# Attention and expert layer on one core: the denominators of odd query tiles taken from the second pass, and the four projection matmuls of a block issued in one step

### What does this kernel compute?

```python
def reference(x, W_attn, W_out, b_out, ...):          # x: (4, 1024, 256) f32
    h = layernorm(x)
    q, k, v = split(h @ W_attn)                       # 16 query heads of 16, 4 key heads of 16, 4 value heads of 64
    q, k = rope(q), rope(k)
    scores = einsum('bkgqd,bkld->bkgql', q, k) / 4    # 1024 keys for each query
    probs = softmax(scores, axis=-1)
    ctx = einsum('bkgql,bkle->bkgqe', probs, v)       # 16 heads x 64 = 1024 wide
    x = x + ctx @ W_out + b_out
    x = x + experts(layernorm(x))                     # small top-2 expert layer, a stage of its own
```

### What does the change do?

The first pass's units alternate: even ones do as before; odd ones (query tiles 1 and 3 of each head) do only their maximum, and no `sum_exp`. Their `lnden` stays zero, so that their `probabilities` come out unnormalized. GpSimd adds up these probabilities of the odd tiles over the 8 key steps (2 heads x 256 queries in each of 128 partitions, 7 additions a block). In step 1 of the next block two matmuls with a matrix of ones (`sum_keys`) add them up over the partitions, VectorE takes the reciprocal of the 256 columns (`invert`), and in step 3 GpSimd multiplies the odd tiles of the stored context by it (`divide`). The four projection matmuls of a block are all issued in step 5 rather than one in each of steps 1, 2, 4 and 6; they wait for the divided context. After the last block `sum_keys`, `invert` and `divide` run once more, ahead of the last projections.

```diff
+        key_sums = sb("key_sums", [P, 2, 2, HT // 2])
+        inverse = sb("inverse", [P, 2, HT // 2])
+        ones = sb("ones", [P, DV])
...
+                nc.vector.memset(ones[:, :], 1.0).then_inc(consts, 1)
+                nc.vector.memset(lnden[:, :, :], 0.0).then_inc(consts, 1)
...
-            at_ln, at_neg, at_proj, at_add = 1, 2, (1, 2, 4, 6), 7
+            at_ln, at_neg, at_sum, at_divide, at_proj, at_add = 1, 2, 1, 3, {5: (0, 1, 2, 3)}, 7
             def unit(j):
                 return j // TPB, j % TPB // QUAD, j % QUAD, bank_s1 + 2 * (j % 2)
+            def summed(j):
+                return j % 2 == 0
+            def sums(j):
+                return j // 2 + 1
+            def odd_tiles(a):
+                return a.rearrange("p (a e q) -> p a e q", e=2, q=P)[:, :, 1, :]
...
-                for k in range(4):
-                    set_rstd(pool, k, k % 2)
+                def divide(pb):
+                    rows = odd_tiles(ctx_t[:, pb % (2 * QUAD), :])
+                    pool.wait_ge(b_ctx, pb + 1)
+                    pool.wait_ge(b_inv, pb + 1)
+                    nc.gpsimd.tensor_tensor(rows, rows, inverse[:, pb % 2, :].rearrange("p (a q) -> p a q", q=P),
+                                            ALU.mult).then_inc(b_norm, 1)
+                for n in range(UNITS):
+                    pb, kt = n // TPB, n % TPB
+                    new = probs[:, n % RING, :, :].rearrange("p h (a e q) -> p h a e q", e=2, q=P)[:, :, :, 1, :]
+                    total = key_sums[:, pb % 2, :, :].rearrange("p h (a q) -> p h a q", q=P)
+                    if kt == 1:
+                        old = probs[:, (n - 1) % RING, :, :].rearrange("p h (a e q) -> p h a e q", e=2, q=P)[:, :, :, 1, :]
+                        pool.wait_ge(b_exp2, n + 1)
+                        if pb >= 2:
+                            pool.wait_ge(b_den, pb - 1)
+                        nc.gpsimd.tensor_tensor(total, old, new, ALU.add).then_inc(b_sum, 1)
+                    if kt > 1:
+                        pool.wait_ge(b_exp2, n + 1)
+                        pool.wait_ge(b_sum, (TPB - 1) * pb + kt - 1)
+                        nc.gpsimd.tensor_tensor(total, total, new, ALU.add).then_inc(b_sum, 1)
+                    if kt == at_divide and pb > 0:
+                        divide(pb - 1)
+                    if n in (UNITS - 13, UNITS - 9, UNITS - 5, UNITS - 2):
+                        k = (UNITS - 13, UNITS - 9, UNITS - 5, UNITS - 2).index(n)
+                        set_rstd(pool, k, k % 2)
+                divide(BLOCKS - 1)
...
                     if j >= 2:
-                        pe.wait_ge(b_exp1, j - 1)
+                        if summed(j - 2):
+                            pe.wait_ge(b_exp1, sums(j - 2))
+                        else:
+                            pe.wait_ge(b_max, j - 1)
                     for k in range(2):
...
+                def sum_keys(pb):
+                    pe.wait_ge(b_sum, (TPB - 1) * (pb + 1))
+                    if pb >= QUAD:
+                        pe.wait_ge(b_added, pb - QUAD + 1)
+                    if pb > 0:
+                        pe.wait_ge(b_inv, pb)
+                    for h in range(2):
+                        mm = nc.tensor.matmul(ps[h * DV:(h + 1) * DV, bank_misc, D:2 * D], ones[:, :],
+                                              key_sums[:, pb % 2, h, :], start=True, stop=True)
+                    mm.then_inc(b_den, 1)
                 def project(pb, part):
                     quad, pairs, tile = projection(pb)
                     if part == 0:
-                        pe.wait_ge(b_ctx, QUAD * (quad + 1))
+                        pe.wait_ge(b_norm, QUAD * quad + QUAD - 1)
+                        pe.wait_ge(b_inv, min(pb, BLOCKS))
                         if pb > QUAD:
                             pe.wait_ge(b_added, pb - QUAD)
+                    if part == QUAD - 1:
+                        pe.wait_ge(b_norm, QUAD * quad + QUAD)
...
+                    if kt == at_sum and pb > 0:
+                        sum_keys(pb - 1)
                     if kt in at_proj and pb >= QUAD:
-                        project(pb, at_proj.index(kt))
+                        for part in at_proj[kt]:
+                            project(pb, part)
                     context(n)
...
+                sum_keys(BLOCKS - 1)
...
                 def log_sum(pb):
-                    act.wait_ge(b_exp1, TPB * (pb + 1))
-                    nc.scalar.activation(lnden[:, pb % 2, :], den[:, pb % 4, :], ACT.Ln).then_inc(b_ln, 1)
+                    even = [a.rearrange("p (u e) -> p u e", e=2)[:, :, 0] for a in (lnden[:, pb % 2, :], den[:, pb % 4, :])]
+                    act.wait_ge(b_exp1, sums(TPB * pb + TPB - 1))
+                    nc.scalar.activation(even[0], even[1], ACT.Ln).then_inc(b_ln, 1)
                 def probabilities(n):
@@ -762,17 +838,19 @@
                     if n >= RING:
                         act.wait_ge(b_pv, n - RING + 1)
+                        act.wait_ge(b_sum, (TPB - 1) * ((n - RING) // TPB) + max((n - RING) % TPB, 1))
                     nc.scalar.activation(probs[:, n % RING, :, :], ps[:, bank_s2:bank_s2 + 2, :],
                                          ACT.Exp).then_inc(b_exp2, 1)
-                for j in range(LEAD - 1):
+                for j in range(0, LEAD - 1, 2):
                     sum_exp(j)
                     if j == TPB:
                         log_sum(0)
                 for n in range(UNITS):
                     pb, kt = n // TPB, n % TPB
                     probabilities(n)
-                    if n + LEAD - 1 < UNITS:
+                    if n + LEAD - 1 < UNITS and summed(n + LEAD - 1):
                         sum_exp(n + LEAD - 1)
                     if kt == at_ln and pb + 1 < BLOCKS:
                         log_sum(pb + 1)
...
+                def invert(pb):
+                    dve.wait_ge(b_den, pb + 1)
+                    if pb >= 2:
+                        dve.wait_ge(b_norm, pb - 1)
+                    nc.vector.reciprocal(inverse[:, pb % 2, :], ps[:, bank_misc, D:2 * D]).then_inc(b_inv, 1)
...
+                    if kt == at_sum and pb > 0:
+                        invert(pb - 1)
...
+                invert(BLOCKS - 1)
```

More of the change, by code:

```diff
@@ L295, in _ @@
                     sp.wait_ge(a_stored[par], 1 + 16 * nstores)
-                sp.wait_ge(consts, 3 + KRING)
+                sp.wait_ge(consts, 5 + KRING)
                 fetch_kv(sp, 0)
@@ L308, in _ @@
                     nc.gpsimd.memset(k3[e][:, :].bitcast(F32), 1.0).then_inc(consts, 1)
-                pool.wait_ge(consts, 3 + KRING)
+                pool.wait_ge(consts, 5 + KRING)
                 nh, half = QK // DK, DK // 2
@@ L515, in layer_kernel @@
         b_ctx = sem("b_ctx")
+        b_sum = sem("b_sum")
+        b_den = sem("b_den")
+        b_inv = sem("b_inv")
+        b_norm = sem("b_norm")
         bank_s1, bank_s2, bank_ctx, bank_misc = 0, 4, 6, 7
```

### Where does the old version spend its time?

The page is one execution under the profiler, slowest core; times in us unless marked ns, Lnnn a source line. Parts: engine busy times, 40 slices in busy tenths (PEclk is TensorE's granted clock), DMA queues, the critical chain, the costliest instruction groups (busy, mean ns, idle before and its releaser), DMA issues. The chain is left out here.

```text
span 1298.5 us, 17431 instructions
## 1 busy us (share of the span) xinstructions
PE 1213.4 (93%) x5312; PEld 462.1 (36%) x5312; DVE 881.8 (68%) x1477; ACT 1119.5 (86%) x1809; POOL 121.9 (9%) x167
## 2 busy tenths in 40 slices
PE   6886799999999999999999999999999999999887
PEld 4553223333333333333333333333333333333554
DVE  5877666666666666666666666666666666662686
ACT  3444899999999999999999999999999999995121
POOL 6888100000000000000000000000000000000010
PEclk9997699999999999999999999999999999999999
DMA  4657211111111111111111111111111111100011
GB/s 143 190 174 226 60 38 45 43 41 44 44 46 46 45 47 47 47 46 47 47 47 46 47 46 47 47 47 47 47 47 47 47 47 47 35 2 2 24 48 57
DMA packets 64691, 74.31 MB, mean 57 GB/s; under 512 B 25714, under 2 KB 39779, under 8 KB 64611
## 3 DMA queue, kind: packets, MB, share of 16 engines
q1 hardware_dynamic: 64050, 72.54, 20.0%
q10 hardware_dynamic: 560, 0.79, 0.2%
HBM read 53.36 MB, written 19.92 MB: 56 GB/s over the span
## 5 line engine op out<-in xcount | busy, mean ns | idle before, releaser
L790 DVE TENSOR_REDUCE negm<-ps 128x1 f32<-128x1024 f32 x512 | 625.9, 1223 | 328.2 <-PE ps L674 328.2
L751 ACT ACTIVATE ps<-ps,negm 128x1024 f32<-128x1024 f32 x512 | 568.5, 1110 | 10.8 <-DVE negm L790 10.8
L703 PE MATMUL ps<-probs,vg 128*64 128x512 f32 x2048 | 553.9, 619 | 21.5 <-DVE ctx_t L814 11.5
L765 ACT ACTIVATE probs<-ps 128x1024 f32<-128x1024 f32 x512 | 534.6, 1044 | 15.4 <-PE ps L688 13.3
L674 PE MATMUL ps<-k,q 48*128 48x512 f32 x1024 | 261.6, 508 | 16.5 <-ACT ps L751 14.2
L674 PEld LDWEIGHTS ps<-k,q 48*128 48x128 f32 x1024 | 97.2, 187 | 428.2 <-issue 294.7
L688 PE MATMUL ps<-q,k 50*128 50x512 f32 x1024 | 217.1, 420 | 3.3 <-ACT probs L765 0.7
L715 PE MATMUL ps<-wo,ctx_t 128*128 128x256 f32 x512 | 175.7, 428 | 2.6 <-DVE xs L821 1.8
L703 PEld LDWEIGHTS ps<-probs,vg 128*64 128x64 f32 x2048 | 103.2, 135 | 193.2 <-issue 192.8
L571 POOL TENSOR_TENSOR rstd<-var_eps,neg_half 128x2 f32<-128x2 f32 x16 | 11.4, 712 | 1125.3 <-DVE var_eps L556 1125.3
L751 ACT ACTIVATION_READ_ACCUMULATOR ps<-ps,negm 128x1 f32 x512 | 115.0, 225 | 0.0
(11 more groups left out here) (61 smaller groups left out, 490.6 us busy)
## 6 DMA issues: line engine op xcount, KB each, us to landing
q<-qk_parts SPq DMA_DIRECT2D x384, 64.0 KB, 2.6
qk_parts<-parts_t SPq DMA_DIRECT2D x16, 512.0 KB, 4.0
k<-qk_parts SPq DMA_DIRECT2D x64, 128.0 KB
vg<-v_rows SPq DMA_DIRECT2D x32, 256.0 KB, 8.1
xs<-in_L_attn_x_dram SPq DMA_DIRECT2D x8, 512.0 KB, 5.5
v_rows<-v_out SPq DMA_DIRECT2D x8, 512.0 KB, 5.2
k<-qk_parts SPq DMA_DIRECT2D x64, 64.0 KB
q<-shift_rows SPq DMA_DIRECT2D x256, 2.0 KB
```

Of the source, the lines that this page charges most:

```text
L703: mm = nc.tensor.matmul(ps[h * DV:(h + 1) * DV, bank_ctx, :], vg[pb // 2 % KRING][:, kt, :], probs[:, n % RING, h, :], start=(kt == 0), st ...
L751: nc.scalar.activation(tile, tile, ACT.Exp, bias=negm[:, pb % 4, col], accum_out=den[:, pb % 4, col]).then_inc(b_exp1, 1)
L765: nc.scalar.activation(probs[:, n % RING, :, :], ps[:, bank_s2:bank_s2 + 2, :], ACT.Exp).then_inc(b_exp2, 1)
L790: nc.vector.tensor_reduce(negm[:, pb % 4, j % TPB:j % TPB + 1], ps[:, bank:bank + 2, :], AX.XY, ALU.max, negate=True).then_inc(b_max, 1)
```

### What were the times without the change?

| | |
|---|---|
| median of 3 runs | 1301.12 us (1298.38 to 1301.4) |
| profiled execution | 1300.3 us, span 1298.5 us |
| busy in the span | TensorE (PE) 1213.4, ScalarE (ACT) 1119.5, VectorE (DVE) 881.8, GpSimd (POOL) 121.9 |
| stretch 240 to 1200 us (960 us) | PE busy 937.21, ACT 943.19, DVE 643.27, POOL 3.12; granted clock 1.00 |
| `row_max` L790 on DVE | x512, mean 1223 ns |
| `sum_exp` L751 on ACT | x512, mean 1110 ns, and 225 ns for reading the accumulated sum |
| `probabilities` L765 on ACT | x512, mean 1044 ns |
| `keep_context` L814 on DVE | 512 columns, 685 ns; two in a row of one place in the block start at 607.15 and 623.62 us |
| `add_output` L821 on DVE | 256 columns, 412 ns |
| bias add L652 on POOL | 128 x 512 f32, 1277 ns |

### Did it help?

Run time went up by 3.8%.

The change makes the kernel slower: 1349.03 us against 1299.75 us, median of 4 runs each, ratio 1.0375 (95% interval 1.0341 to 1.041). The profiled execution took 1344.27 us.

A forecast was written before the change was run, and what follows sets the result against it. TensorE and ScalarE both bind, and the loop through one pair of banks stays; a block grows from 16.5 to 17.1 us by the reciprocal. +35 us over 58 blocks, 7 back, +4 at the end: 1332 us, range 1290 to 1372.

The forecast's parts named there:

- The loop: Probabilities, scores, probabilities through one pair of banks: 1.63 us without sum_exp, 2.0 us with one; four of each make 14.5 us.
- The row of projections: Step with all four projections: they cost TensorE 2.0 instead of 2.9 us, but next scores come about 1.7 us late.
- The matmuls with ones: Sum with ones on TensorE: about 0.6 us added, costing 0.3 us of delay to the next scores.
- Loop, row and ones together, without the reciprocal: One block before VectorE's reciprocal is counted: 16.5 us, no gain.
- The reciprocal: VectorE, step 1, between two maxima: guessed four passes of 0.41 us against 0.8 us slack; next sum_exp 0.6 us late.
- GpSimd's additions: Additions of the odd tiles' probabilities on GpSimd: 1.3 us each, they fit in.
- The size: Whole kernel: 0.6 us x 58 blocks = +35 us, first blocks and start 7 us back, tail +4 us; about 1332 us.
- The way to the other side: Reciprocal hides, projections overlap ScalarE better, TensorE's 16.0 us rules: block 0.4 us shorter, 1277 us; faster 0.20.

### Why was the prediction right?

The forecast was a slower kernel, 1332 us in 1290 to 1372; it took 1349.03 us. The mechanism, a loop through one pair of banks with two places that lengthen it, was the one that the runs show. Two of the steps came out by luck, and they are named below.

- **The main cause of the measured outcome.** The change takes four exponentials of 1.09 us a block from ScalarE, but ScalarE and TensorE pass the second pass's scores through one pair of PSUM banks, and the freed time turned into waits in that loop. Two places of a block lose what was gained and more. In step 5 four projections in a row (1.99 us) stand ahead of the next scores; with two of the four left out the kernel took 1295.8 us, 53 us less. In step 1 a reciprocal of 1748 ns lies between two maxima on VectorE and makes the `sum_exp` of step 3 wait 0.64 us; with a plain copy of 414 ns in its place the kernel took 1304.2 us, 45 us less. With both it took 1249.8 us, 99 us less: the two add up.
- **The loop.** The prediction took 1.63 us for `probabilities` to `probabilities` where no `sum_exp` lies between, and 2.0 us where one does. In the changed kernel such distances away from the projections are 1.60 to 1.67 us and 2.13 us (601.40 to 603.53 us). So the first was right and the second 0.13 us short, in three places of a block, and the logarithm of the denominators in step 1 (0.10 us of ScalarE) was not counted: about 0.5 us a block too little. With the measured distances the bare loop takes 15.1 us a block and not 14.5, so that halving ScalarE's work could give some 1.4 us of the 16.5, and not 4.4.
- **The row of projections.** The forecast was that it brings the next scores 1.7 us later than the loop wants, which makes 2.0 + 1.63 + 1.7 = 5.3 us for the two distances across it; measured 5.27 us (613.40 to 618.67). This step was right. ScalarE's idle time there, 1.71 us, is another quantity and agrees by chance: 0.6 us of it stands in every distance without a `sum_exp`, and a wait of 0.41 us for a maximum just before it belongs to the 5.27 us as well. That the row itself is cheap for TensorE (1.99 us for four, against 0.70 us each) was right and helped little: the kernel before with nothing changed but the four projections put in a row took 1355.9 us, 56 us more. The time of TensorE summed up is not what counts, but how much of it stands between two scores in one step.
- **The matmuls with ones.** Forecast 0.6 us of TensorE, measured 0.65 us; but the forecast delay of 0.3 us in the loop did not come: the distance behind them is 1.67 us (607.36 to 609.03), 0.04 more than the 1.63 of the bare loop.
- **Loop, row and ones together, without the reciprocal.** Forecast 16.5 us a block, no gain; with the copy for the reciprocal 16.6 us and 1304.2 us, within 5 us of the kernel before. That this sum came out is in part luck: the 0.5 us a block missing in the loop and the 0.3 us too much for the ones nearly cancel.
- **The reciprocal.** No row of before priced one of 256 columns, and four plain passes, 1.6 us, were a guess; it took 1748 ns, 4.2 times the copy's 414. Against the 0.8 us of slack that the forecast gave VectorE there, 1.6 us would make `sum_exp` 0.8 us late and not 0.6, as it had it; measured were 0.64 us behind 1.75, so that the slack was nearer 1.1 us. The direction hung on this guess: at the price of one plain pass the kernel took 1304.2 us, the same as before within 2%. The Trainium skill, "VectorE: DVE Perf Modes", section "First, the fixed hardware budget", says that the reciprocal divides iteratively, with a repeat count of 8. The trace agrees in that it costs several times a plain pass; (1748 - 414) / 256 = 5.2 ns more a column is what this case shows of its price.
- **GpSimd's additions.** Forecast 1.3 us each and no effect; they took 1278 ns. But they slow VectorE: the first operation of `turn_shift` went from 157 to 826 ns, which the prediction didn't have. It cost little: with six of the seven additions and the division narrowed to a column that operation took 150 ns, and the kernel 1343.3 us, within the changed kernel's uncertainty. The maximum that is delayed makes ScalarE wait 0.41 us in step 5, but there ScalarE has to wait for TensorE's row in any case: the two distances across the row took 5.29 us without that wait. The Trainium skill, "SBUF — State Buffer", section "Who interferes with whom", states that a VectorE instruction with two SBUF inputs contends with a GpSimd one that reads SBUF; 157, 826 and 150 ns agree with it.
- **The size.** 17 us of the 49 were missed. From the copy of the context in the first block with projections to that in the last block there are 59 distances, which took 43.7 us more than before; the forecast had 35. The block was put at 0.6 us longer and grew by 0.8 us in the middle of the attention (17.27 for 16.47). The start and the first blocks gave back 3.0 us, not 7. The tail cost 2.0 us instead of 4: from the last context copy to the last added output 10.5 us before, 12.5 after. With 1.3 us of the last stage these terms make up the 44.0 us between the profiled executions. The medians are 49 us apart, since the profiled execution of the changed kernel was the fastest of its four (1344.27 to 1351.95 us).
- **The way to the other side** was that the reciprocal hides and the projections overlap better, 1277 us. Neither happened. Projections one a step, in steps 3 to 6 of the changed kernel, gave 1345.2 us, no better than in a row: the distance from step 6 to 7 got 0.65 us shorter, and longer distances from step 7 to step 2 took that up.

### What carries over to other kernels?

Where two engines hand one buffer to and fro, take the distance from one hand-over to the next as the unit of account, and ask for each step what stands in the queue ahead of the hand-over. Work taken from one of the two engines only turns into waits beyond the slack of that loop, and work moved together to spare an engine some time can cost more than it spares, because it is no longer hidden in small pieces. An idle time beside a suspect is not the suspect's cost: part of it may stand in every round of the loop, so compare whole distances with and without it. And a wait that a trace shows is worth nothing if a longer one follows in the same loop and takes it up: ask which wait ends last in that step before a fix is priced.

### What did the runs show of the hardware beyond what was expected?

- Small VectorE operations in SBUF are held beside GpSimd's instructions. In the changed kernel one runs from 610.58 to 611.43 us, and the addition beside it from 610.13 to 611.41 us: a subtraction of 128 x 8 values took 157 ns before, 826 ns on average beside the additions; with the copy in the reciprocal's place the collision moved to another operation of `turn_shift`, which took 1126 ns instead of 167. A cast with a single input in SBUF was slowed too, from 172 to 630 ns. The maxima, read from PSUM, took 1209 ns on average, no longer than before (1223). The first two operations of `turn_shift` before the change, then the second after it (busy us, mean ns of one):

```profile
L801 DVE CAST shift_parts<-shift 128x8 fp32r<-128x8 f32 x64 | 11.0, 172 | 2.2
...
L798 DVE TENSOR_TENSOR shift<-negm,lnden 128x8 f32<-128x8 f32 x64 | 10.0, 157 | 0.0
...
L879 DVE CAST shift_parts<-shift 128x8 fp32r<-128x8 f32 x64 | 40.3, 630 | 2.2
```

- VectorE's reciprocal from PSUM took 1748 ns for 256 columns; the two-column one of the expert stage took 166 ns, which told nothing of the price of a wide one.
